# Preparing the next sequence beside the down projection, in a two-layer transformer kernel

## The diff under test

For every sequence but the first, the two layer norms (`stats` and `apply` 0 and 1), the turning of their result (`norm_t` 0) and the projection to q and k (`qk` 0) move from `BESIDE2` to half-steps 24 to 31 of `BESIDE1`, beside the previous sequence's layer-0 attention, among the four down projections, which are spread over half-steps 25 to 30 (25 and 29 before). In `BESIDE2` the split into bf16 parts moves from half-steps 11 and 12 to 1 and 2, the turned rows of q from 15 and 17 to 7 and 8, those of k from 19 and 21 to 15 and 17, and the projection to v from 12 to 7. The statistics now wait for the residual of the sequence before (`res1`), since they come ahead of it in the list. The order of every sequence is now listed by itself in place of one repeated list for six of them; counting is rewritten for that, and the program was and is fully unrolled.

```diff
 BESIDE2 = (
-    (1, "preparation 1", "stats", 0),
-    (3, "preparation 1", "apply", 0),
-    (3, "preparation 1", "stats", 1),
+    (1, "preparation 1", "part1", 0),
+    (2, "preparation 1", "part2", 0),
+    (2, "preparation 1", "parts_in_rows", 0),
     (5, "attention 2", "keep_y"),
     (5, "end of attention 1", "group_out", 0, 3),
-    (6, "preparation 1", "apply", 1),
     (7, "end of attention 1", "att_t", 0),
-    (8, "preparation 1", "norm_t", 0),
+    (7, "preparation 1", "v", 0),
+    (7, "preparation 1", "rows", 0, "q", 0),
+    (8, "preparation 1", "rows", 0, "q", 1),
     (9, "end of attention 1", "project", 0),
-    (9, "preparation 1", "qk", 0),
     (9, "end of attention 1", "stats", 2),
-    (11, "preparation 1", "part1", 0),
     (11, "end of attention 1", "apply", 2),
     (11, "end of attention 1", "stats", 3),
-    (12, "preparation 1", "v", 0),
-    (12, "preparation 1", "part2", 0),
-    (12, "preparation 1", "parts_in_rows", 0),
     (13, "preparation 1", "res1"),
     (14, "end of attention 1", "apply", 3),
-    (15, "preparation 1", "rows", 0, "q", 0),
-    (17, "preparation 1", "rows", 0, "q", 1),
+    (15, "preparation 1", "rows", 0, "k", 0),
+    (17, "preparation 1", "rows", 0, "k", 1),
     (18, "end of attention 1", "norm_t", 1),
-    (19, "preparation 1", "rows", 0, "k", 0),
-    (21, "preparation 1", "rows", 0, "k", 1),
     (21, "end of attention 1", "qk", 1),
...
     (23, "experts", "expert", 6),
+    (24, "next preparation 1", "stats", 0),
     (25, "experts", "down", 0),
-    (29, "experts", "down", 1),
+    (26, "next preparation 1", "apply", 0),
+    (27, "next preparation 1", "stats", 1),
+    (28, "experts", "down", 1),
+    (29, "next preparation 1", "apply", 1),
     (29, "experts", "down", 2),
-    (29, "experts", "down", 3),
+    (30, "next preparation 1", "norm_t", 0),
+    (30, "experts", "down", 3),
+    (31, "next preparation 1", "qk", 0),
 )
...
-def second_half(att1, ffn, pro2):
-
-    beside = chosen(BESIDE1, {"preparation 2": pro2, "experts": ffn})
+def second_half(att1, ffn, pro2, following):
+
+    beside = chosen(BESIDE1, {"preparation 2": pro2, "experts": ffn, "next preparation 1": following})
...
+    orders = ([start + second_half(True, False, False, True),
+               first_half(False, True, True) + second_half(True, False, True, True)]
+              + [first_half(True, True, True) + second_half(True, True, True, s < SEQS - 1) for s in range(2, SEQS)]
+              + [first_half(True, True, False) + second_half(False, True, True, False),
+                 first_half(True, False, False) + second_half(False, True, False, False)])
...
                     if w == 0:
+                        if not now.first_seq():
+                            dve.wait_ge(res1_ready, now.seq(1))
                         dve.wait_ge(x_loaded, now.seq(16, 16))
```

More of the change, by code:

```diff
@@ L221, with __init__ @@
 class Slot:
-    def __init__(self, times, order, before, earlier):
-        self.times, self.order, self.earlier = times, order, earlier
-        self.base, self.per, self.index = dict(before), {}, {}
+    def __init__(self, order, before, done, earlier):
+        self.order, self.base, self.done, self.earlier = order, dict(before), dict(done), earlier
+        self.index = {}
         for name, kinds in FILLS.items():
@@ L229, in __init__ @@
             self.index[name] = {n: i for i, n in enumerate(fills)}
-            self.per[name] = len(fills)
-        self.done = {}
-        assert times == 1 or all(self.per[n] % 2 == 0 for n in ("wide", "score"))
     def after(self):
-        return {n: self.base[n] + self.times * self.per[n] for n in FILLS}
+        return {n: self.base[n] + len(self.index[n]) for n in FILLS}
     def place(self, name, at, task):
@@ L240, in place @@
         if found:
[L241 to L248, removed]
+            return self.base[name] + self.index[name][found[-1]]
+        return self.earlier.place(name, len(self.earlier.order) - 1, task)
 def slots():
@@ L254, in slots @@
               ("rows", 0, "k", 1)] + tiles_of(0, 0, AHEAD) + [("max_rows", 0, 0)])
-    out, before, done = [], SETUP_FILLS, {}
[L256 to L264, removed]
+    orders = ([start + second_half(True, False, False, True),
[3 more added lines that the diff above has]
+                 first_half(True, False, False) + second_half(False, True, False, False)])
+    out, before, done = [], SETUP_FILLS, {}
+    for order in orders:
+        out.append(Slot(order, before, done, out[-1] if out else None))
         for task in order:
-            done[task] = done.get(task, 0) + times
-        out.append(slot)
-        before = slot.after()
+            done[task] = done.get(task, 0) + 1
+        before = out[-1].after()
     assert all(n == SEQS for n in done.values()), done
@@ L276, with __init__, past @@
 class Now:
[L279 to L283, removed]
+    def __init__(self, slot):
+        self.slot, self.n = slot, 0
     def seq(self, per=1, c=0):
-        return self.count(self.slot.done.get(self.slot.order[self.n], 0) * per + c, per)
+        return self.past(self.slot.order[self.n], per) + c
     def first_seq(self):
         return self.seq() == 0
+    def past(self, task, per=1):
+        return (self.slot.done.get(task, 0) + self.slot.order[:self.n].count(task)) * per
     def fill(self, name, task=None):
@@ L299, in walk @@
     for slot in SLOTS:
[L300 to L303, removed]
+        now = Now(slot)
+        for now.n, task in enumerate(slot.order):
+            part(now, *task)
 def program(nc, t, out):
@@ L435, in wide_of @@
         def wide_of(now, task=None):
-            first, per = now.fill("wide", task)
-            return first % 2, now.count(first + 1, per), now.count(first // 2, per // 2), now.count(first // 2 + 1, per // 2)
+            n = now.fill("wide", task)
+            return n % 2, n + 1, n // 2, n // 2 + 1
         def score_of(now):
-            first, per = now.fill("score")
-            return first % 2, now.count(first + 1, per), now.count(first - 1, per)
+            n = now.fill("score")
+            return n % 2, n + 1, n - 1
         def turn_of(now):
-            first, per = now.fill("turn")
-            return now.count(first + 1, per), now.count(first, per)
+            n = now.fill("turn")
+            return n + 1, n
         def step_of(now, layer, i):
@@ L468, in store @@
             def store(s):
-                slot = next(a for a in SLOTS if a.done.get(DOWN, 0) <= s < a.done.get(DOWN, 0) + a.times * a.order.count(DOWN))
-                last = slot.place("score", len(slot.order) - 1, DOWN)[0] + (s - slot.done[DOWN]) * slot.per["score"]
+                slot = next(a for a in SLOTS if a.done.get(DOWN, 0) == s and DOWN in a.order)
+                last = slot.place("score", len(slot.order) - 1, DOWN)
                 sp.wait_ge(score_free, last + 1)
@@ L666, in part @@
                     buf, full, _, _ = wide_of(now)
-                    first, per = (c // 2 for c in now.fill("step"))
-                    if half == 0 and first >= RING:
-                        act.wait_ge(pv_done, now.count(first - RING + 1, per))
+                    step = now.fill("step") // 2
+                    if half == 0 and step >= RING:
+                        act.wait_ge(pv_done, step - RING + 1)
                     act.wait_ge(wide_full, full)
@@ L674, in part @@
                 elif name == "values" and args[1] % BLOCKS == BLOCKS - 1:
-                    first, per = step_of(now, *args)
-                    act.wait_ge(pv_done, now.count(first + 1, per))
+                    act.wait_ge(pv_done, step_of(now, *args) + 1)
                     nc.scalar.activation(o_t[:, :], pv[:, :], ACT.Copy).then_inc(ot_ready, 1)
@@ L931, in router_full @@
             def router_full(now):
-                first, per = now.fill("turn", ("router",))
-                return now.count(first + 1, per)
+                return now.fill("turn", ("router",)) + 1
             walk(part)
@@ L962, in turn_read @@
             def turn_read(now, task):
-                first, per = now.fill("turn", task)
-                pe.wait_ge(turn_free, now.count(first + 1, per))
+                pe.wait_ge(turn_free, now.fill("turn", task) + 1)
             shared = {}
@@ L974, in written @@
                 for task in tasks:
-                    first, per = now.fill("wide", task)
-                    counts[first % 2] = max(counts.get(first % 2, (0, 0)), (first // 2 + 1, per // 2))
-                buf, _, _, _ = wide_of(now) if fill else (None,) * 4
+                    n = now.fill("wide", task)
+                    counts[n % 2] = max(counts.get(n % 2, 0), n // 2 + 1)
+                buf = None
                 if fill:
[L979 to L982, removed]
+                    n = now.fill("wide")
+                    buf = n % 2
+                    counts[buf] = max(counts.get(buf, 0), n // 2)
+                for b, c in counts.items():
```

(10 more changed lines are left out.)

## What the kernel has to compute

```python
x = x + attn(layernorm(x))                 # attn normalizes its input once more:
#   zn = layernorm(z) * ln_scale + ln_bias; qkv = zn @ w_qkv
#   softmax(q k^T / SCALING) v, 16 heads of 8; out @ w_proj + b_proj; returns z + out
x = x + ffn(layernorm(x))
#   h = rms(x); q, k = rms(heads(h wq)), rms(heads(h wk)); causal softmax attention
#   router over 4 experts, top 2; moe = sum_e wts[:, e] * o_e, each o_e ends in a "down" product
#   the first 32 columns of both additions are zero
```

## Where the time went without the edit

| what | value |
|---|---|
| median of 3 runs | 1506.11 us (1505.44 to 1510.46) |
| the profiled execution | 1507.75 us, span 1506.0 us |
| PE busy | 1203.4 us (80%) |
| DVE busy | 1002.2 us (67%) |
| ACT busy | 788.4 us (52%) |
| POOL busy | 189.2 us (13%) |
| mean granted TensorE clock | 0.929 |
| chain that ended last, by engine | PE 42%, DVE 29%, issue 12%, ACT 9%, DVEq 4%, POOL 3% |

### One profiled run, no edit

How to read it: one execution, slowest core, us unless ns; L and a number is a source line. 1 busy time by engine, 2 the same in 40 slices (tenths; PEclk the granted TensorE clock), 3 DMA queues, 4 the chain that set the end, 5 groups by cost and what they waited for, 6 DMA issues and landing times.

```text
span 1506.0 us, 22039 instructions
## 1 busy us (share of the span) xinstructions
PE 1203.4 (80%) x8370; PEld 604.0 (40%) x8370; DVE 1002.2 (67%) x2361; ACT 788.4 (52%) x916; POOL 189.2 (13%) x239
## 2 busy tenths in 40 slices
PE   1696589878887888878887888878888788877877
PEld 1333234423444334523354334534345234444544
DVE  1675887786487846796477865877477964654522
ACT  1264275646555574646646564546746475453342
POOL 8103010210020100301012100301002100110000
PEclk8698799989999899999999899999999999988788
DMA  2000000000000000000000000000000000000000
GB/s 68 8 1 8 0 1 1 8 1 0 1 8 8 1 1 8 8 1 1 1 8 8 1 1 7 3 6 1 1 8 1 1 0 1 8 1 1 8 1 7
DMA packets 12630, 7.90 MB, mean 5 GB/s; under 512 B 1129, under 2 KB 12526, under 8 KB 12526
## 3 DMA queue, kind: packets, MB, share of 16 engines
q1 hardware_dynamic: 12526, 6.50, 1.5%
HBM read 4.40 MB, written 2.10 MB: 4 GB/s over the span
## 4 chain that ended last, share of the span: by engine, by line
PE 42%; DVE 29%; issue 12%; ACT 9%; DVEq 4%; POOL 3%; POOLq 0%; DMA 0%; ACTq 0%
DVE neg_max L821 13%; PE score L1051 8%; PE wide L1132 8%; PE pv L1093 7%; PE wide L1078 5%; PE score L1144 4%; DVEq L720 4%; ACT probs L672 4%; DVE n L750 2%; PE turn L959 2%; PE wide L1035 2%; ACT L672 2%; DVE x L922 1%; ACT k_t L656 1%; PE score L1054 1%
## 5 line engine op out<-in xcount | busy, mean ns | idle before, releaser
L821 DVE TENSOR_REDUCE neg_max<-score 128x1 f32<-128x512 f32 (+3 forms) x1024 | 561.0, 585 | 217.7 <-PE score L1054 146.9
L672 ACT ACTIVATE probs<-wide 128x1024 f32<-128x1024 f32 (+3 forms) x512 | 429.0, 863 | 338.8 <-PE wide L1078 200.9
L1051 PE MATMUL score<-k_t,q_t 128*128 128x512 bf16 (+3 forms) x1024 | 363.0, 371 | 155.4 <-DVE neg_max L821 119.0
L1078 PE MATMUL wide<-q_t,k_t 128*128 128x512 bf16 (+3 forms) x1024 | 279.9, 346 | 13.7 <-DVE q_t L809 4.8
L1051 PEld LDWEIGHTS score<-k_t,q_t 128*128 128x128 bf16 x1024 | 99.5, 99 | 476.0 <-DVE neg_max L821 350.6
L1093 PE MATMUL pv<-probs,v_one 128*32 128x512 f32 (+3 forms) x2048 | 237.2, 536 | 1.0 <-ACT probs L672 0.8
L1078 PEld LDWEIGHTS wide<-q_t,k_t 128*128 128x128 bf16 x1024 | 95.9, 100 | 94.7 <-ACT probs L672 25.4
L662 ACT ACTIVATE q_t<-turn 128x1024 bf16<-128x1024 bf16 x64 | 65.4, 1021 | 90.9 <-PE turn L1065 90.4
L1054 PE MATMUL score<-mask_qk,id_b 128*128 128x128 bf16 x512 | 111.8, 224 | 0.0
L1081 PE MATMUL wide<-mask_kq,id_b 128*128 128x128 bf16 x512 | 103.2, 223 | 0.0
L1132 PE MATMUL wide<-att_t,wt 128*128 128x512 f32 x144 | 73.7, 651 | 12.1 <-ACT k_t L656 7.3
(11 more groups left out here) (156 smaller groups left out, 1415.8 us busy)
## 6 DMA issues: line engine op xcount, KB each, us to landing
x<-in_L_attn_z_dram SPq DMA_DIRECT2D x8, 256.0 KB, 2.9
out_dram<-x SPq DMA_DIRECT2D x8, 256.0 KB, 2.3
room<-in_L_ffn_e_l_dram SPq DMA_DIRECT2D x2, 256.0 KB
room<-in_L_ffn_e_up_dram SPq DMA_DIRECT2D x2, 128.0 KB
room<-in_L_ffn_e_w_dram SPq DMA_DIRECT2D x2, 128.0 KB
room<-in_L_ffn_e_l_dram SPq DMA_DIRECT2D x2, 128.0 KB
room<-in_L_ffn_e_down_dram SPq DMA_DIRECT2D x2, 128.0 KB
room<-in_L_attn_w_qkv_dram SPq DMA_DIRECT2D x1, 192.0 KB
```

The costliest lines, as they stand in the source:

```text
L672: nc.scalar.activation(probs[:, i % RING, 2 * half:2 * half + 2, c0:], wide[buf][:, :, c0:], ACT.Exp).then_inc(wide_free[buf], 1)
L821: nc.vector.tensor_reduce(neg_max[:, layer, qb, h:h + 1], score[buf][:, 0:width], AX.X, ALU.max, negate=True).then_inc(score_free, 1)
L1051: ins = nc.tensor.matmul(score[buf][:, 0:width], q_t[layer][:, h // 2, P * qb:P * (qb + 1)], k_t[layer][:, h % 2, h // 2, 0:width], start= ...
L1078: ins = nc.tensor.matmul(wide[buf][:, k, c0:], k_t[layer][:, k, pair, P * kb:P * (kb + 1)], q_t[layer][:, pair, c0:], start=True, stop=not ...
```

## Measured

The edit cost 4.6% of the run time.

The kernel after takes 1577.61 us (median of 4 runs, 1575.28 to 1578.91) against 1507.45 us before: ratio 1.0457, 95% interval 1.0433 to 1.0481. It is 70 us slower.

The account below looks back on a forecast made before the run. No single engine was taken to bound the steady rounds, TensorE and VectorE taking turns; the second sequence's preparation was a bare chain. Terms -8 + 1 - 1 - 2 = -10 us gave 1496 us, range 1483 to 1512.

Parts of the forecast that it names:

- Work that leaves the head shortens it by its own time: Head of the round following each steady tail: it loses 4.7 us of VectorE work; with row copies spread, -4.3 us.
- The tail pays 1.9 us of TensorE work and 2 us of stalls: Tail of each of six steady rounds: grows by 1.9 us of TensorE and 2 us of stalls, +4 us.
- The row copies spread over more steps of the head: Head of the following round: row copies spread over more steps, counted with the lost VectorE work as -4.3 us.
- The second sequence's bare chain gets 8 us shorter: Second sequence's preparation: 4.7 us VectorE, 1.5 us waiting and 1.9 us TensorE leave the chain, about 8 us less.
- GpSimd's copies: Second sequence's preparation: the copies move away from the normalization that took 4.78 us, counted as another 1 us gained.
- its danger: Six heads give back only 2 us each, tails lose 5: +18 against -8, 1516 us; slower had chance 0.25.

## Afterwards

### Why the prediction was wrong

The forecast was 1496 us; measured were 1577.61 us, 70 us over the kernel before. A steady round takes one layer-0 and one layer-1 attention. Below, its "tail" runs from the first down projection of the experts to the first masked step of layer 1, which is where the preparation went; its "head" runs from there to the next head normalization, which is where the preparation came from. The "VectorE pieces" are the two statistics and two applications of the layer norms.

The main cause is that TensorE's part of the moved preparation, the turning of the norm and the q/k projection, was hidden where it stood and is not hidden where it went. With only norm, turning and projection moved the kernel took 1543.89 us; with only the norm's VectorE pieces moved, 1518.23 us. The difference is 26 us by the medians (2.57% against 0.92% over the kernel before, each beside its own runs). At full clock it is 2.6 us in each of five steady rounds, and the second sequence's layer-0 attention, which takes up a preparation too and has no experts beside it, grows by 5.2 us (136.2 to 141.4, from the first head normalization to the second). The rest is not isolated; four of the five tails with TensorE's part ran at a lower clock. Adding the spread down projections brings 1565.44 us, 22 us more, and adding the early split and rows 1577.61 us, 12 us more; the VectorE pieces alone had cost 14 us. So TensorE's part is the largest of four, though the noise does not set it clear of the downs.

1. *Work that leaves the head shortens it by its own time (forecast -4.3 us a round).* This step failed first. In the head VectorE and TensorE hand two score buffers back and forth, and TensorE waits there anyway. With the VectorE pieces (4.3 us of VectorE's busy time) gone the head went from 48.35 to 46.82 us; with TensorE's 2.2 us of turning and projection gone too, only to 46.49 us: TensorE's busy time there fell from 41.97 to 39.76 us at the same clock, and its idle time rose from 4.85 to 6.73 us. TensorE's work had filled waits there, and taking it away gained 0.3 us. In the full change the head gave back nothing: 48.79 us at full clock, 50.33 us at 0.97, for the reason under 3.

2. *The tail pays 1.9 us of TensorE work and 2 us of stalls (forecast +4).* The kind was right, the size too small: at full clock the tail went from 24.70 to 30.75 us, +6.1. (Five steady rounds have this tail, not six; the sixth has only the spread downs.) Its parts, from kernels with one part each at the same clock: VectorE pieces +1.9, turning and projection +2.9, spread downs +1.3 on top of these (+2.3 alone, where the time rose to 1524.32 us). The 1.9 us were the projection; the turning, 0.60 us, was put at nothing, and it brings a wait for a single buffer besides. The norm's transposes and the transposed row maxima of the next group share one PSUM tile, so the latter wait until ScalarE, busy with exponentials, has copied the former out. TensorE's timeline in the kernel with only norm, turning and projection moved shows the wait:

```profile
788.71 0.60 PE L945 MATMUL turn<-id_f,n 128*128 128x128 f32 x4
...
790.80 0.61 PE L1051 MATMUL turn<-id_b,q_tok 128*128 128x128 bf16 x8 [1.05 <-ACT n_t L607]
791.25 0.59 PE L1064 MATMUL wide<-q_t,k_t 128*128 128x512 bf16 x2
791.68 1.89 PE L994 MATMUL wide<-wqkv,n_t 128*128 128x256 f32 x8
```

   The three downs that ran as one block of 48 matmuls ended in one wait of 1.47 us for VectorE's sums; spread, they end in three, of 0.94, 1.48 and 1.48 us. Each is followed by a score tile that needs the buffer of those sums. With the downs spread, one of them stands behind the turning, and the wait of 1.05 us is not there, which fits the 1.3 us that spreading adds here against 2.3 us alone. Ahead of the tail the first statistics cost another 1.3 us that the sum did not have: with only norm, turning and projection moved, the stretch up to the first down took 100.70 us with them and 99.40 us in the round without, both at a clock of 0.97, and TensorE waits 1.34 us there for the maximum behind them.

3. *The row copies spread over more steps of the head, which helps.* They did the opposite. The split of q and k into bf16 parts now stands in the first steps of layer 1's attention, among many score tiles that each need a maximum, and VectorE does not take a maximum while it runs. Its timeline in the kernel after:

```profile
1001.07 0.69 DVE L783 CAST part<-rest 128x1024 bf16<-128x1024 f32 x1
1001.92 1.61 DVE L787 TENSOR_TENSOR q_tok<-rest,part 128x512 bf16<-128x512 f32 x1 [0.17 <-issue]
1001.94 0.11 DVE L786 MEMSET q_tok<- 128x64 uint32 x1
1003.46 0.87 DVE L808 TENSOR_REDUCE neg_max<-score 128x1 f32<-128x512 f32 x2
```

   TensorE waits 2.64 us for that maximum. The product took 1.61 us; in the kernel before the same one took 0.65 us. It now starts 0.08 us after the start of GpSimd's subtraction for k (1001.84 us, 1.15 us long); in the kernel before that subtraction started only when the product had ended. The Trainium skill (SBUF — State Buffer, "SBUF: two separate sides") says that VectorE operations with two inputs in SBUF and GpSimd operations that read SBUF lock a shared pair of ports for a whole instruction. The 1.61 us agree with this. By GpSimd's records, which are rough, not every GpSimd operation locks VectorE out: the product of 0.65 us at 796.38 us in the kernel before ran beside GpSimd's 128x4 `rstd` (795.76 us, 1.32 us long). With split, v projection and rows back at their old steps the kernel took 1565.44 us, 12 us less by the medians.

4. *The second sequence's bare chain gets 8 us shorter.* (Its preparation has no layer-1 attention beside it.) It did not: the second sequence's first score came at 153.53 us against 153.00 us before, and the first sequence's head normalization for layer 1, which ends this stretch, 2.3 us later. The norm was not what that chain waited for: beside it ran the end of the first sequence's attention (last values, output turned, projected, residual, two more norms), and VectorE copies the turned rows, without which no score starts, behind the last of those norms. With only the VectorE pieces moved the first score came at 150.91 us; a kernel that changes nothing there (only the downs spread) had 153.05 us, so about 2 us was gained. With turning and projection moved too it came at 154.29 us. In the kernel after, split and q rows stand ahead of the last group's normalization and the projection in the order of VectorE and TensorE, and hold up the residual from 130.95 to 139.25 us. With them back at their old steps the residual came at 133.41 us and the first score still only at 154.60 us, so what they hold up in one chain they save in the other. The one term that came true is GpSimd's copies: without them beside it, the slow normalization took 2.88 us in place of 4.78 us, but its wait for GpSimd grew from 1.24 to 2.50 us. The work listed in a serial stretch was added up; the longer of two chains should have been followed.

5. *The clock was left out.* TensorE's two levels are 1.2 and 2.4 GHz, and the mean granted clock of a stretch says how much of it ran at the lower one ("half clock"). Before, the tail ran at a granted clock of 1.00; after, four of the five tails of rounds with a moved preparation had a mean clock of 0.85 to 0.95 and took 32.40 to 33.14 us; the fifth, at 1.00, took 30.75 us. In the tail at 0.85 the low clock showed in its first block of down matmuls (3.15 us against 2.00), right after a wait of 1.34 us for a maximum that stood behind the moved statistics; the tail at 1.00 had the same wait, so the wait alone does not decide it. Two rounds of the kernel after with the same instructions took 181.90 and 187.1 us; the longer one had about 17 us more at half clock. That is 0.3 us for each us of half clock, so about 4 us of the 13 us that a typical round grew by (27 us of half clock against 14 before). The runs of the kernel before give about the same: 1498.80 us at a mean clock of 0.937 and 1510.92 us at 0.926, which is 12 us for some 35 us more of half clock. At these rates the clock's share of the whole 70 us is some 14 to 16 us, an estimate from the mean clocks of the two profiled runs (0.929 and 0.918, 45 us more of half clock); it is contained in the parts above. The Trainium skill (TensorE: Matmul & The Clock Gate, "Terms") prices a stretch at half clock at half its length; 17 us would make 8.5 us by that, an estimate, against 5.2 us measured here; TensorE's busy time grew by 6.6 us, so part of it went into waits. No run set the clock by itself, so this share is not isolated, and what brings the low clock stays open.

The forecast named as its danger tails that lose 5 us and heads that give back 2 us. That is what happened to the kernel with norm, turning and projection alone (+4.8 and -1.8 at full clock), but the time forecast for it was 1516 us and that kernel took 1543.89 us: the second sequence's preparation gained nothing, its layer-0 attention grew by 7.2 us, the statistics cost 1.3 us a round ahead of the tail, and the clock fell. The rest of the 70 us came with the downs and the early split.

### What to carry to other kernels

Before work is moved from one stretch to another, ask of each engine whether it is waiting in the stretch that gives and in the one that takes: work that filled a wait costs next to nothing where it is (0.3 us in this head), and its full time where its engine is busy (2.9 us in this tail). Small pieces put between producer and consumer of a two-deep buffer cost a stall each, so keep such blocks together rather than spread them. In a serial stretch follow the longer chain; what runs beside it is not gained when it leaves.

### What the runs showed of the hardware

A low granted clock in a stretch does not cost in proportion. A head at 0.96 took 48.35 us in the kernel before, and one at 1.00 took 48.25 us in the kernel with only its downs spread: TensorE was busy 42.19 and 40.98 us in them, so the difference went into its waits. In the tail, where TensorE waits less, the same work took 29.49 us at 1.00 and 31.88 us at 0.84 (the kernel with only norm, turning and projection moved).
